# Moving the next block's vertical interpolation ahead of the second up filter on TensorE and ScalarE

## The diff under test

In the loop over pairs, the call of `lin` (TensorE) moves from behind the second down filter to behind the first down filter, ahead of the second up filter. The call of `lin_copy` (ScalarE) moves from behind the copy of the result to behind the first down filter's high part, ahead of the two slope copies. Conditions and waits inside the two functions stay the same.

```diff
                             first_up(u)
                         if 1 <= u <= PAIRS:
                             first_down(u - 1)
+                        if u % IN_PAIRS == 0 and u // IN_PAIRS + 1 < BLOCKS:
+                            lin(u // IN_PAIRS + 1)
                         if u < PAIRS:
                             second_up(u)
                         if u >= 2:
                             second_down(u - 2)
-                        if u % IN_PAIRS == 0 and u // IN_PAIRS + 1 < BLOCKS:
-                            lin(u // IN_PAIRS + 1)
...
                             up1_high(u)
                         if 1 <= u <= PAIRS:
                             dn1_high(u - 1)
+                        if u % IN_PAIRS == 0 and u // IN_PAIRS + 1 < BLOCKS:
+                            lin_copy(u // IN_PAIRS + 1)
                         if u < PAIRS:
                             slope(u)
                         if u + 2 < PAIRS:
                             high_part(u + 2)
                         if u >= 2:
                             result(u - 2)
-                        if u % IN_PAIRS == 0 and u // IN_PAIRS + 1 < BLOCKS:
-                            lin_copy(u // IN_PAIRS + 1)
```

## The program it belongs to

```python
def layer_0(sx, w_down, w_conv, w_up):          # sx: (8, 512, 128, 128)
    x = grouped_conv(sx, w_down, strides=(2, 2))     # (8, 256, 64, 64)
    # k-means over the channels of image 0, a two-part gaussian mixture
    # for each image: one gate for each channel
    ...
    pre_up = gate[:, :, None, None] * x + x
    up = jnp.repeat(pre_up, 2, axis=1) * w_up[None, :, None, None]
    return _bilinear_up_x2(up) + sx                  # (8, 512, 128, 128)

def layer_1(input, bias, up_filter, down_filter):    # 12 taps each
    out = input + bias[None, :, None, None]
    out = _sep_upfirdn(out, up_filter * 2, 2, 1, UP_PAD)      # 256 x 256
    out = jax.nn.leaky_relu(out, 0.2) * 2 ** 0.5
    return _sep_upfirdn(out, down_filter, 1, 2, DOWN_PAD)     # 128 x 128
```

## Where the time went without the edit

| what | value |
|---|---|
| time, median of 3 runs | 1573.57 us (1572.71 to 1575.54) |
| the profiled execution's own time | 1569.88 us |
| its span, slowest core | 1567.9 us (8 cores: 1563.9 to 1567.9) |
| TensorE matmul busy | 1427.8 us, 91% of the span |
| VectorE busy | 985.6 us, 63% |
| ScalarE busy | 825.4 us, 53% |
| GpSimd busy | 612.3 us, 39% |
| share of TensorE in the chain that ended last | 77% |

### One profiled run, no edit

One profiled execution on the slowest core, in us unless ns is written; L12 is line 12 of the kernel. 1 busy time (PEld: TensorE's weight loads), 2 busy tenths in 40 slices (PEclk: granted clock), 3 DMA queues, 4 the chain that ended last, 5 costly groups with the idle time before them and its releaser, 6 DMA issues.

```text
span 1567.9 us, 32013 instructions; the slowest of 8 cores (1563.9 to 1567.9 us)
## 1 busy us (share of the span) xinstructions
PE 1427.8 (91%) x11547; PEld 1233.9 (79%) x11547; DVE 985.6 (63%) x2059; ACT 825.4 (53%) x1683; POOL 612.3 (39%) x967
## 2 busy tenths in 40 slices
PE   3997993119999999999999999999999999999998
PEld 1455431008999999999999999999999999999998
DVE  1224415876767676766776776776766776676675
ACT  0110021115666666666666666666666666666665
POOL 2630000104444444444444444444444444444441
PEclk9997996559999999999999999999999999999999
DMA  9997795001222222222222222222222222222101
GB/s 280 338 333 250 247 338 163 0 0 45 58 58 58 58 58 59 58 69 61 58 58 59 58 59 58 58 59 58 58 64 67 64 71 67 59 59 59 31 28 41
DMA packets 112411, 145.94 MB, mean 93 GB/s; under 512 B 20608, under 2 KB 86144, under 8 KB 104064
## 3 DMA queue, kind: packets, MB, share of 16 engines
q1 hardware_dynamic: 112256, 143.90, 30.8%
HBM read 106.14 MB, written 37.75 MB: 92 GB/s over the span
## 4 chain that ended last, share of the span: by engine, by line
PE 77%; issue 3%; DVE 3%; ACT 0%; POOL 0%; DVEq 0%; POOLq 0%
PE bank L976 29%; PE twin L954 12%; PE bank L986 12%; PE bank L964 11%; PE twin L964 11%; PE bank L924 2%; DVE prod L1131 0%; DVE maha L1118 0%; DVE sums L1135 0%; DVE wdiff L1114 0%; DVE diff L1105 0%; PE bank L941 0%; ACT sq L1013 0%; POOL lift L897 0%; DVE top L1129 0%
## 5 line engine op out<-in xcount | busy, mean ns | idle before, releaser
L976 PE MATMUL bank<-down_t,leaky 128*128 128x128 f32 x4096 | 498.3, 275 | 0.2 <-DVE leaky L1193 0.2
L976 PEld LDWEIGHTS bank<-down_t,leaky 128*128 128x128 f32 x4096 | 479.0, 191 | 0.5 <-issue 0.3
L904 POOL TENSOR_TENSOR x_l<-x_sum,x_h 128x256 fp32r<-128x256 f32 x256 | 187.3, 732 | 683.4 <-ACT x_h L1034 683.4
L1193 DVE SCALAR_TENSOR_TENSOR leaky<-twin,slope_t 128x512 f32<-128x512 f32 x256 | 177.1, 692 | 309.2 <-ACT slope_t L1047 309.2
L1040 ACT ACTIVATE dn_h<-bank 128x512 fp32r<-128x512 f32 x256 | 153.7, 600 | 304.2 <-PE bank L976 304.2
L1200 DVE TENSOR_TENSOR up_l<-twin,up_h 128x512 fp32r<-128x512 f32 x256 | 177.1, 692 | 64.7 <-ACT up_h L1028 34.9
L1184 DVE SCALAR_TENSOR_TENSOR x_sum<-lift,coef,img 128x128 f32<-128x128 f32 x512 | 191.1, 413 | 0.0
L1028 ACT ACTIVATE up_h<-twin 128x512 fp32r<-128x512 f32 x256 | 153.5, 600 | 60.3 <-PE twin L954 57.0
L1193 DVE SCALAR_TENSOR_TENSOR leaky<-bank,slope_t 128x512 f32<-128x512 f32 x256 | 177.1, 692 | 0.6 <-ACT slope_t L1047 0.6
L1206 DVE TENSOR_TENSOR dn_l<-bank,dn_h 128x512 fp32r<-128x512 f32 x256 | 174.3, 681 | 1.6 <-ACT dn_h L1040 1.6
L1047 ACT ACTIVATE slope_t<-bank 128x512 f32<-128x512 f32 x256 | 153.6, 600 | 28.0 <-PE bank L964 0.7
(11 more groups left out here) (218 smaller groups left out, 2301.5 us busy)
## 6 DMA issues: line engine op xcount, KB each, us to landing
rows<-in_x_first SPq DMA_DIRECT2D x32, 1024.0 KB, 23.5
rows<-in_x_own SPq DMA_DIRECT2D x32, 1024.0 KB, 15.1
out<-res SPq DMA_DIRECT2D x64, 512.0 KB, 3.4
conv_dram<-own_px SPq DMA_DIRECT2D x8, 512.0 KB, 16.0
low<-conv_dram SPq DMA_DIRECT2D x32, 128.0 KB, 4.0
img<-in_x_own SPq DMA_DIRECT2D x32, 0.5 KB, 7.7
cst<-in_consts SPq DMA_DIRECT2D x1, 447.0 KB, 6.5
filter_at<-in_consts SPq DMA_DIRECT2D x1, 256.0 KB, 16.4
```

What stands on the lines that cost most here:

```text
L904: nc.gpsimd.tensor_tensor(x_l[u % 3][:], x_sum[u % 3][:], x_h[u % 3][:].bitcast(F32), ALU.subtract).then_inc(x_low, 1)
L976: mm = pe.matmul(d1_acc[u % 2][:, at:at + W], leaky[u % 2][k][:, i, j * P:(j + 1) * P], down_t[:, k, :], start=(k == j == i == 0), stop=(k ...
L1193: v.scalar_tensor_tensor(out=leaky[u % 2][k][:].rearrange("p i h -> p (i h)"), in0=u2_acc[k][:], scalar=GAIN, in1=slope_t[k][:], op0=ALU.m ...
```

## On the chip

Change in run time: -0.15%.

| | before | after |
|---|---|---|
| median of 20 runs each | 1573.93 us | 1572.47 us |
| ratio (95% interval) | | 0.9985 (0.9978 to 0.9992) |
| the profiled execution: span of the slowest core | 1567.9 us | 1568.8 us |
| TensorE matmul busy | 1427.8 us | 1429.6 us |

A forecast was written before the change was run, and what follows sets the result against it. TensorE was taken to bound the steady part, worth 0; the start of the loop saves 1.3 us by the filled wait and 0.7 by the clock: 1573.6 - 1.3 - 0.7 = 1571.6 us, range 1569.0 to 1574.8.

The forecast's parts named there:

- the steady part does not wait for the move: Steady blocks: TensorE is busy 400 of 400 us, the change only reorders its instructions, and ScalarE's copy hardly delays the slope copy.
- the feared cost of 0.1 to 0.2 us per block: ScalarE, waiting for the interpolation, delays leaky and the down filter in 31 blocks: 3 to 6 us, about 1577 us; slower 0.06.
- the steady part is worth 0: Steady blocks: each interpolation costs 0.85 us in both orders, with no extra gap at the present seams to save.
- filling the wait is worth 1.2 to 1.4 us: First pair, between the up filters: the interpolation fills TensorE's 1.41 us idle time for up_l, saving 1.2 to 1.4 us.
- push the second up filter back by about 0.2 us: First pair: the interpolation, about 1.7 us at half clock, overfills the 1.41 us gap and delays the second up filter about 0.2 us.
- the clock would give something more, 0 to 1.5 us, 0.7 taken: Start of the loop: without the gap the clock rises up to 3 us earlier, saving 0 to 1.5 us more, 0.7 taken.
- the old rise: Kernel before, start of the loop: the clock rises near 358.8 us, 4.7 us after the idle gap ended.
- cover the time in which VectorE makes `leaky`: Pair 1's first up filter, 1.3 us at half clock, covers leaky, ready about 0.7 us after its slope copy.

## Afterwards

### Why the prediction was right, and where one term of it was off

**The main cause of the measured outcome.** The kernel became 0.15% faster (ratio 0.9985, 0.9978 to 0.9992), 2.4 us of 1573.93, mainly because of one interpolation of the 31 that moved, the first. In pair 0 there is no down filter, so the move puts it into the 1.41 us in which TensorE waits for `up_l`, the low part of the first up filter's sum, which VectorE makes. That takes the interpolation off the path while it would have run at half clock, and it lets the clock rise earlier. With that one moved alone, the way from the first up filter to the first second down filter fell from 16.1 to 13.7 us, as with the whole change. With the 30 others moved and that one left, it stayed at 15.9 us (before 14.9 to 16.1 over the eight cores), and the rest of the loop fell by 0.8 us. These are distances between matmuls, medians of the eight cores of one profiled execution each; the whole times of these two kernels (ratios 0.9999, 0.9975 to 1.0022, and 0.9992, 0.9983 to 1.0001) can't tell the parts apart.

**That the steady part does not wait for the move: right.** TensorE is busy for 400 of 400 us at 2.4 GHz before and after, and a reordering of its instructions removes no wait there. ScalarE, which now waits for the interpolation ahead of the slope copies, was the feared cost of 0.1 to 0.2 us per block. In the trace its copy ends at 920.86 us, before the last matmul that the slope copy needs (920.92 us), and the slope copy starts at 920.96 us; TensorE's idle times show one wait for `leaky` in the whole loop, 0.2 us, as before.

**That the steady part is worth 0: a little off.** The prediction saw no seam that the move could save. The rest of the loop took 1196.4 us before and 1195.65 after, 0.75 us or 0.025 us per block: a pair with an interpolation takes 5.44 us instead of 5.47. With the 30 steady moves alone it was 1195.6 us. About 0.017 us of each 0.025 lies in the second down filter of that pair (0.700 us instead of 0.717, average of 30 blocks), and not at the interpolation. What makes its matmuls follow faster was not found.

**That filling the wait is worth 1.2 to 1.4 us: the step that was mis-sized.** The prediction took the 1.41 us of idle time as the room, and expected the interpolation of 1.7 us to push the second up filter back by about 0.2 us. It was not pushed back: its second matmul starts 3.65 us after the first matmul of the loop before (354.68 - 351.03) and after (355.14 - 351.49). The whole interpolation left the path, 1.7 us at half clock. Idle time is a poor measure of room, as it is counted from the modelled end of the last matmul. Counted from starts on core 1 before, the last matmul of the first up filter, at 352.26 us, would have let another start at 352.47, since such matmuls, shown as 0.41 us long, start 0.21 us apart (351.87 and 352.08 in the kernel after). The second matmul of the second up filter starts at 354.68, and back to back these start 0.43 us apart, so the first could have been as late as 354.25. That is 1.78 us of room, and the interpolation just fits. The Trainium skill (TensorE: Matmul & The Clock Gate, "Step-by-step: what each phase is for") says that a matmul's drain overlaps with the next one's fill, so that the distance of back-to-back matmuls holds no drain; the starts in this trace agree (0.21 us apart, 0.41 us long).

**That the clock would give something more, 0 to 1.5 us, 0.7 taken: right in kind, its size partly luck.** With the wait filled, TensorE went from 1.2 to 2.4 GHz 5.1 us after the first matmul of the loop instead of 8.1 us (core 1; 4.1 to 5.7 instead of 6.1 to 8.5 us over the eight cores). The prediction read the old rise 0.3 us too early, at 358.8 us, where the granted clock puts it at 359.1. It also let all of the 3 us run faster, up to 1.5 us, though 1.7 us of them were the interpolation, which it had already taken off. On core 1 only 1.2 us of other work was left between the two times, which halved is 0.6 us; 1.7 + 0.6 = 2.3 us, where this core measured 2.2 (15.9 - 13.7) and the medians 2.4. The 0.7 was picked from a range and not worked out.

Where the clock rises soonest, one wait takes some of it back. The prediction had the first up filter of pair 1, 1.3 us at half clock, cover the time in which VectorE makes `leaky`, the bent sums that the first down filter needs; at full clock that filter takes 0.7 us. On five of the eight cores after, the first down filter starts 0.26 to 0.30 us behind the last matmul ahead of it instead of 0.12, held by `leaky`; the idle times don't show it, only the starts do.

Two runs show that it is the filled wait. With the same matmul run once more in the wait, and still at its old place, the distance fell from 16.1 to 14.5 us although TensorE had more to do, and the rise came 4.4 to 5.3 us after the first matmul. With the interpolation ahead of the loop and the wait open, the rise stayed 7.7 to 8.6 us after the first matmul, and 1.7 us of removed work were worth 1.1 us. So the split into 1.7 and 0.7 us is one of two: taken in the other order, the earlier rise is worth 1.6 us, and the interpolation, which then costs 0.85 us at full clock, the other 0.8. The Trainium skill (TensorE: Matmul & The Clock Gate, "What's actually happening") says that the throttled clock is the default and that activity releases it. The traces agree: on core 1 TensorE had one wait of 1.41 us in the 8.1 us before the rise, and closing it brought the rise 2.9 us forward.

**The sum.** 1.3 + 0.7 = 2.0 us was forecast, and a time of 1571.6 us; the median was 1572.47. Inside the loop 2.4 + 0.75 = 3.15 us were measured, so the forecast was short by 0.4 us for the interpolation and 0.75 us for the steady part. By whole runs the gain is 2.4 us (1.3 to 3.5), an interval that holds both 2.0 and 3.15; that it lies so near 2.0 is not a proof of the terms.

### What to carry to other kernels

A periodic piece of work that costs nearly the same wherever it stands in a full steady loop can still be placed for the first iteration: look for the pass in which the pipeline is filling and the bounding engine waits, and put it there. If TensorE is still at half clock in that pass, filling the wait can pay twice, as here: the work taken off the path would have cost 1.7 us instead of 0.85, and what followed reached the full clock 2.9 us sooner. It pays once per run of the loop, so the gain stays small, here 2.4 of 1573.93 us. How much work a wait can take is read from the starts of the matmuls around it; here a wait shown as 1.41 us took 1.7. A saving of 2 us behind a stage whose length differs by 5 us between cores is read from distances inside the loop, not from spans.

### What the runs showed of the hardware that was not expected

- More work made a stretch shorter. One additional interpolation in the wait, 1.7 us of TensorE's time at half clock, brought the second down filter 1.6 us forward, since the clock rose 5.2 us after the first matmul instead of 8.1 (core 1).
- A wait of 1.41 us amid matmuls at half clock is enough to keep the clock down longer. Over 24 cores in three kernels with the wait open the rise came 6.1 to 8.6 us after the first matmul, over 24 in three with it filled 4.1 to 5.7. Work ahead of the loop did not make up for it: with the interpolation at 345.57 us, 2.8 us before the first up filter, the rise still came 8.2 us after that filter began (core 1).
- The rise is not equally late on every core. Before, seven cores needed 15.7 to 16.1 us for the start of the loop and one 14.9; its clock rose already 6.1 us after its first matmul, where the others took 7.7 to 8.5. What sets that apart no run shows.
